# Reordering the plan stage and the stage between attention and experts in a fused layer

**Trace summary.** How to read it: one execution, slowest core, us unless ns; L and a number is a source line. 1 busy time by engine, 2 the same in 40 slices (tenths; PEclk the granted TensorE clock), 3 DMA queues, 4 the chain that set the end, 5 groups by cost and what they waited for, 6 DMA issues and landing times.

```text
span 322.7 us, 6461 instructions
## 1 busy us (share of the span) xinstructions
PE 267.4 (83%) x1943; PEld 134.4 (42%) x1947; DVE 180.3 (56%) x434; ACT 227.5 (71%) x364; POOL 84.1 (26%) x137
## 2 busy tenths in 40 slices
PE   2689966997989898989898989896776987999940
PEld 1555634221212121212122222225565977999930
DVE  4798956245363535353545453536698526777713
ACT  3448725798999999999999999982587413555510
POOL 8893311211010101010101010403028735444430
PEclk9999978999999999999999999999899997999995
DMA  7999690010101010101010000179801135111014
GB/s 200 364 399 402 235 189 3 4 43 12 28 12 28 12 28 12 28 12 28 17 24 19 22 22 18 26 260 346 119 12 41 52 88 165 37 35 33 27 41 186
DMA packets 29012, 29.31 MB, mean 91 GB/s; under 512 B 15342, under 2 KB 22914, under 8 KB 28865
## 3 DMA queue, kind: packets, MB, share of 16 engines
q1 hardware_dynamic: 27536, 26.21, 27.2%
q0 software_dynamic: 1456, 2.86, 2.9%
HBM read 21.62 MB, written 7.45 MB: 90 GB/s over the span
## 4 chain that ended last, share of the span: by engine, by line
PE 38%; issue 17%; ACT 16%; DVE 14%; POOL 6%; DMA 5%; DVEq 1%; SPq 1%; ACTq 1%; POOLq 1%
PE bank L1352 11%; ACT w2T L1054 9%; PE bank L1467 7%; PE bank L1334 6%; PE bank L1475 4%; ACT arenaB L1054 3%; POOL qS L393 2%; DVE arenaC L553 2%; PE bank L1485 2%; DVE arenaB L941 1%; PE bank L1240 1%; ACT w1T L1080 1%; ACT w2T L1080 1%; DMA keys_in<-kparts_dram 1%; DMA x_sb<-in_x_dram 1%
## 5 line engine op out<-in xcount | busy, mean ns | idle before, releaser
L741 DVE TENSOR_TENSOR arenaA<-bank,arenaA 128x512 f32<-128x512 f32 x80 | 55.2, 690 | 77.1 <-PE bank L1352 77.0
L1054 ACT ACTIVATE arenaB<-bank 128x1024 f32<-128x1024 f32 x80 | 77.4, 1021 | 4.1 <-PE bank L1334 2.1
L1054 ACT ACTIVATE w2T<-bank 128x1024 f32<-128x1024 f32 x80 | 76.6, 1030 | 3.7 <-PE bank L1334 3.2
L1334 PE MATMUL bank<-qS,keys 64*128 64x512 bf16 x328 | 62.5, 386 | 11.7 <-ACT w2T L1054 7.3
L1334 PEld LDWEIGHTS bank<-qS,keys 64*128 64x128 bf16 x328 | 15.6, 93 | 98.7 <-ACT w2T L1054 51.6
L1087 ACT ACTIVATE mask_u<-bank,arenaB 128x128 f32<-128x128 f32 x92 | 26.1, 369 | 34.9 <-PE bank L1467 34.9
L1352 PE MATMUL bank<-arenaB,vcur 128*32 128x512 f32 x320 | 42.6, 604 | 2.5 <-DVE vcur L734 2.2
L1352 PE MATMUL bank<-w2T,vcur 128*32 128x512 f32 x320 | 42.6, 605 | 0.2 <-DVE arenaA L741 0.2
L418 POOL CAST keep<-flags 128x1 f32 x11 | 2.1, 188 | 139.6 <-DVE arenaC L653 138.0
L1467 PE MATMUL bank<-arenaB 128*128 128x128 f32 x184 | 26.6, 291 | 2.8 <-DVE arenaB L933 2.3
L1475 PE MATMUL bank<-arenaB,mask_u 128*128 128x128 f32 x184 | 25.4, 283 | 0.7 <-ACT mask_u L1087 0.7
(11 more groups left out here) (317 smaller groups left out, 350.4 us busy)
## 6 DMA issues: line engine op xcount, KB each, us to landing
mask_u<-in_L_ffn_w_dram SPq DMA_DIRECT2D x2, 2048.0 KB, 10.4
mask_u<-in_mask_BxSxS_bk_dram SPq DMA_DIRECT2D x6, 560.5 KB, 12.5
ctx_sb<-in_ctx_dram SPq DMA_DIRECT2D x3, 768.0 KB, 13.3
qS<-qparts_dram SPq DMA_DIRECT2D x4, 448.0 KB
mask_u<-in_mask_BxSxS_bk_dram SPq DMA_DIRECT2D x6, 240.0 KB, 10.8
keys_in<-kparts_dram SPq DMA_DIRECT2D x40, 32.0 KB
mask_u<-in_mask_BxSxS_bk_dram SPq DMA_DIRECT2D x1, 1121.0 KB, 8.1
qparts_dram<-arenaA SPq DMA_DIRECT2D x2, 512.0 KB, 7.8
```

The costliest lines, as they stand in the source:

```text
L741: nc.vector.tensor_tensor(a, bank[:, 4 + k % 2, :], a, ALU.add).then_inc(s["ac"], 1)
L1054: nc.scalar.activation(probs[u % 8], bank[:, 2 * (u % 2):2 * (u % 2) + 2, :].rearrange("p a b -> p (a b)"), ACT.Exp, scale=SCALE).then_inc ...
L1334: last = mm(bank[:, 2 * (u % 2) + a, :], keys[rows, g, :], qS[rows, g, cols], start=not hides, stop=True, tile_position=(64 * a, 0))
```

**Old kernel.**

- median of three runs: 326.3 us
- profiled execution, its span: 324.42 us, 322.7 us
- start to the first exponential of the loop: 57.41 us
- last value products end, sums begin to be turned: 218.95 us
- start of the first scatter of rows, first product of a tile loaded back: 239.79 us, 268.32 us
- busy ACT, PE: 227.5 us (71%), 267.4 us (83%)
- busy shares in 218.9 to 230.6 us: PE 8.76, DVE 6.85, ACT 3.15 us of 11.70

**Reference program.**

```python
# S, D, H = 1024, 128, 16; context of 6404 rows; E, F = 8, 512; top 2 experts
xn = layernorm(x)
q, k, v = heads(xn @ Wq.T + bq), heads(ctx @ Wk.T + bk), heads(ctx @ Wv.T + bv)
scores = where(mask, lowest, q @ k.T / sqrt(8))          # mask: 1024 x 6404
x = x + (softmax(scores) @ v) @ Wo.T + bo
xn2 = layernorm(x)
p, e = top_k(softmax(xn2 @ gate_w.T), 2)
x = x + sum over the two e of p * (gelu(xn2 @ w1[e] + b1[e]) @ w2[e] + b2[e])
```

**Change tried.** The last context chunk goes ahead of the second mask sums; the bound's steps are put between those of the key parts; the first key projection reads the tile from the context itself; the accumulator is zeroed by ACT in place of GpSimd. After the loop, the sums are turned in four quarters by products that write only the nine columns used of each 32, and 10 of the 16 expert weight blocks are turned and copied between the quarters. `FIRST` is 5 in place of 4. The core of the diff:

```diff
-FIRST = 4
+FIRST = 5
-XS_CUTS = [(FIRST, 6), (0, FIRST), (6, 12), (12, 18), (18, NT)]
+XS_CUTS = [(FIRST, 8), (0, FIRST), (8, 13), (13, 18), (18, NT)]
...
 # DVE, plan stage
             ors(1, 1, QT)
+            numbers(1)
             key_flags(0)
-            numbers(1)
+            key_flags(1)
             dve.wait_ge(s["kn_ps"], 8)
...
 # PE, plan stage
-                if c == 12:
+                if c == CHUNKS + 1:
                     pe.wait_ge(s["kb_sb"], 1)
...
-                    keep_busy(bank[:, 2, :], 7)
+                    keep_busy(bank[:, 2, :], 2)
                     key_sums(1)
-                if c == 13:
+                    keep_busy(bank[:, 7, :], 1)
                     plan_counts()
-                if c == 14:
-                    plan_places()
...
-            keep_busy(bank[:, 7, :], 4)
-            project(0, s["cb"], s["kv"], True)
+            pe.wait_ge(s["plan_ready"], 1)
+            tile0 = pe.value_load(plan[0:1, 0:1], min_val=0, max_val=T - 1)
+            pe.wait_ge(s["cc_sb"], CHUNKS)
+            mm(b6[:, P:2 * P], wk_turned[:, :], ctx_sb[:, bass.ds(tile0, 1), :]...).then_inc(s["k_first"], 1)
...
 # PE, after the loop
             pe.wait_ge(s["ac"], n * 8 + 2)
             pe.wait_ge(s["vc"], n + 1)
-            sums_turn(0)
-            sums_turn(1)
...
+            for qd in range(4):
+                sums_turn(qd)
+            expert_weights(0, 4)
+            for qd in range(4):
+                pe.wait_ge(s["u_dve"], 5 * qd + 5)
+                for t in range(2 * qd, 2 * qd + 2):
+                    last = nc.tensor.transpose(bank[:, qd, (t % 2) * P:(t % 2 + 1) * P], ctxq[:, t, :], ident[:, :])
                 last.then_inc(s["cq_ps"], 1)
+                if qd < 3:
+                    expert_weights(4 + 2 * qd, 5 + 2 * qd)
+                pe.wait_ge(s["cq_sb"], qd + 1)
+                for t in range(2 * qd, 2 * qd + 2):
+                    last = mm(bank[:, (4, 5, 0, 1)[qd], ...], ctxqT[:, t * P:(t + 1) * P], wo_x, start=True, stop=True)
                 last.then_inc(s["at_ps"], 1)
-            keep_busy(b6, 12)
-            pe.wait_ge(s["x2s"], 4)
+                if qd < 3:
+                    expert_weights(5 + 2 * qd, 6 + 2 * qd)
+            expert_weights(10, 12)
...
 # ACT, after the loop
             nc.scalar.preload_act_table(ACT.Sqrt)
-            for hf in range(2):
-                act.wait_ge(s["cq_ps"], hf + 1)
-                nc.scalar.activation(ctxqT[:, 512 * hf:512 * hf + 512], bank[:, hf, :], ACT.Copy).then_inc(s["cq_sb"], 1)
...
+            act.wait_ge(s["xs_fill"], 16 * len(SPARE))
+            expert_weights(0, 4)
+            context_turned(0)
+            expert_weights(4, 6)
+            context_turned(1)
+            expert_weights(6, 8)
+            context_turned(2)
+            expert_weights(8, 10)
+            squares2(0, 2, 2)
+            context_turned(3)
+            squares2(2, 4, 2)
+            squares2(4, 6, 4)
+            squares2(6, 8, 6)
             act.wait_ge(s["sqrt2"], 1)
             nc.scalar.activation(ln[:, 1, :], ln[:, 0, :], ACT.Sqrt).then_inc(s["gtexp"], 1)
             nc.scalar.preload_act_table(ACT.Exp)
             act.wait_ge(s["gt"], GATE_STEPS)
             nc.scalar.activation(soft, soft, ACT.Exp).then_inc(s["gtexp"], 1)
-            act.wait_ge(s["xs_fill"], 16 * len(SPARE))
-            for k in range(16):
...
+            expert_weights(10, 16)
```

More of the change, by code:

```diff
@@ L234, in build @@
                  "gt gtexp gxr gmid rdy gT_ps gT_sb hps hact yps yacc b2ps outs vinit sp_at pool_at dve_at pe_at hs "
-                 "qn_ps kn_ps bd bd_ps bd_sqrt bd_row kones sqr cc_ps cc_sb kk_ps wk_sb own y_gated xs_fill fill rows scat T_ps T_sb stg rank_ps slot tile_tab acc0 acc1 fin tconst s2 bias kzero kb_sb qk_rows qk_ps qk_sb m_qc qsqr rowkey pick k0_ps "
+                 "qn_ps kn_ps bd bd_ps bd_sqrt bd_row kones sqr cc_ps cc_sb kk_ps wk_sb own y_gated xs_fill fill rows scat T_ps T_sb stg rank_ps slot tile_tab acc0 acc1 fin tconst s2 bias k_first kb_sb qk_rows qk_ps qk_sb m_qc qsqr rowkey pick k0_ps "
                  "kc m_kc").split()
@@ L297, in key_rows @@
                 sp.sem_inc(s["sp_at"], 1)
-                sp.wait_ge(copied, i + 1)
+                sp.wait_ge(copied, i + 1 - first)
                 sp.sem_inc(s["sp_at"], 1)
@@ L393, in _ @@
                 nc.gpsimd.memset(qS[64 * w:64 * w + 8, :, :].bitcast(F32), BF16_ONES).then_inc(s["qzero"], 1)
-            for w in range(2):
-                nc.gpsimd.memset(keys_in[64 * w:64 * w + 8, :, :].bitcast(F32), 0.0).then_inc(s["kzero"], 1)
-                pool.wait_ge(s["kzero"], w + 1)
+                pool.wait_ge(s["qzero"], w + 1)
             nc.gpsimd.memset(vcur[:, :, :], 0.0).then_inc(s["vinit"], 1)
@@ L403, in _, with tile_in @@
             nc.gpsimd.tensor_copy(qparts[:, 1, :], qres).then_inc(s["q_sb"], 1)
[L404 to L413, removed]
+            def tile_in(place, cb, projected, before, values=False, first=False):
                 tile = pool.value_load(place, min_val=0, max_val=T - 1)
-                pool.wait_ge(projected, before)
+                if not first:
+                    pool.wait_ge(projected, before)
                 if values:
-                    pool.wait_ge(s["vn"], before)
+                    if not first:
+                        pool.wait_ge(s["vn"], before)
                     nc.gpsimd.tensor_copy(keep[:, :], flags[:, 0, bass.ds(tile, 1)]).then_inc(s["kp"], 1)
@@ L426, in mask_tile @@
                 nc.gpsimd.tensor_copy(mbf[:, :, :], mask_u8[:, :, bass.ds(tile * P, P)]).then_inc(s["m_mb"], 1)
+            pool.wait_ge(s["plan_ready"], 1)
+            pool.wait_ge(s["kb_sb"], 1)
+            pool.wait_ge(s["cc_sb"], CHUNKS)
+            tile_in(plan[0:1, 0:1], s["cb"], s["kv"], 0, True, True)
+            nc.gpsimd.memset(s2row[:, :], float(S2)).then_inc(s["s2"], 1)
+            n = pool.value_load(plan[0:1, 64:65], min_val=1, max_val=T)
+            pool.wait_ge(s["bias"], 1)
+            nc.gpsimd.tensor_copy(keys_in[:, :, :].rearrange("p g k -> p (g k)"), shift_col[:, :].broadcast_to([P, G * P])).then_inc(s["bias"], 1)
             pool.wait_ge(s["gen_ready"], 1)
@@ L564, in key_flags @@
                 c0, c1 = MASK_CUTS[b]
-                sums = bank[:, 3, c0:c1]
+                sums = bank[:, 3 - b, c0:c1]
                 dve.wait_ge(s["ks_ps"], b + 1)
@@ L613, in _ @@
             nc.vector.tensor_copy(plan[0:1, 0:64], pb[0:1, 64:128]).then_inc(s["plan_ready"], 1)
[L615 to L616 removed]
+            nc.vector.tensor_reduce(norms[:, 1:2], bank[0:H, 2, 2 * P:4 * P], axis=AX.X, op=ALU.max).then_inc(s["bd"], 1)
+            dve.wait_ge(s["bd"], 5)
+            nc.vector.tensor_tensor(norms[:, 2:3], norms[:, 0:1], norms[:, 1:2], ALU.mult).then_inc(s["bd"], 1)
             dve.wait_ge(s["cc_sb"], CHUNKS)
[L618 to L619 removed]
+            nc.vector.tensor_reduce(csT[:, :], csums, axis=AX.X, op=ALU.add).then_inc(s["cs_sb"], 1)
             nc.vector.tensor_scalar(bound[:, 4:5], pb[0:1, 8:9], 0.5, None, ALU.is_lt).then_inc(s["pl_sb"], 1)
@@ L654, in parts @@
                                                bvk[:, :].rearrange("p (h d) -> p h d", d=HD), ALU.mult, ALU.add).then_inc(s["vn"], 1)
-            parts(0)
+            def parts(i):
+                key_parts(i, s["kv"], i + 1, s["kch"])
+                value_parts(i)
             dve.wait_ge(s["bd_ps"], 2)
-            nc.vector.tensor_reduce(bound[:, 0:1], bank[0:1, 3, P:P + H], axis=AX.X, op=ALU.max).then_inc(s["bd"], 1)
+            nc.vector.tensor_reduce(bound[:, 0:1], bank[0:1, 2, 0:H], axis=AX.X, op=ALU.max).then_inc(s["bd"], 1)
+            kt = b6[:, P:2 * P]
+            dve.wait_ge(s["k_first"], 1)
+            nc.vector.tensor_scalar(kparts[:, 0, :], kt, qk_col[:, 1:2], None, ALU.add).then_inc(s["kch"], 1)
             dve.wait_ge(s["bd_sqrt"], 1)
             nc.vector.tensor_scalar(bound[:, 2:3], bound[:, 1:2], BOUND / SCALE, None, ALU.is_le).then_inc(s["bd"], 1)
+            dve.wait_ge(s["kch"], 1)
+            nc.vector.scalar_tensor_tensor(kres[:, 0, :], kt, qk_col[:, 1:2], kparts[:, 0, :], ALU.add, ALU.subtract).then_inc(s["kch"], 1)
             dve.wait_ge(s["bd"], 8)
@@ L780, in _, with normalise @@
             dve.sem_inc(s["dve_at"], 1)
-            for hf in range(2):
[L784 to L794, removed]
+            def normalise(qd):
+                dve.wait_ge(s["u_ps"], qd + 1)
+                U = bank[:, qd, :].rearrange("p (t c) -> p t c", c=256)[:, :, 0:H * (HD + 1)].rearrange("p t (h c) -> p t h c", c=HD + 1)
+                c0 = 5 * qd
+                flag, weight, inv = (after[:, 5120 + 64 * k:5120 + 64 * k + 2 * H].rearrange("p (t h) -> p t h", h=H) for k in range(3))
+                tmp = after[:, 5312:5312 + 2 * D].rearrange("p (t h c) -> p t h c", h=H, c=HD)
+                cq = ctxq[:, 2 * qd:2 * qd + 2, :].rearrange("p t (h c) -> p t h c", c=HD)
```

(159 more changed lines are left out.)

127 lines of the change are left out of this document (59 added, 68 removed).

**Outcome.** Change in run time: +2.6%.

The changed kernel takes 332.5 us (median of ten runs, 331.48 to 336.4), the kernel before 325.43 us (median of the ten runs beside it). The ratio is 1.0263, with a 95% interval from 1.0208 to 1.0317: slower by 2.6%. The ratio is that of the means of the fast runs (two of the ten runs before, 329.34 and 329.84 us, were slow), so it is not the quotient of the two medians. The profiled execution of the changed kernel took 335.48 us, 3 us above the median; it has a long late wait, read in the last experiment, that may be part of that.

The account below looks back on a forecast made before the run. The prediction took latency chains, not busy engines, to bound the kernel where the change acts. It summed 326.3 - 3.5 + 10 - 2.1 = 330.7 us, plus 1 us for a lowered clock: 331.7 us, range 326 to 337 us.

Parts of the forecast that it names:

- The first stage: Ahead of the loop: 1.5 us off mask sums to plan, 2 us off plan to first exponential; 3.5 us gained.
- The stall on the preset: Behind the loop: ACT waits for `xs_fill` before its first weight copy, stalling to about 232.5 us.
- The copies behind it: After the stall: ten weight copies, four quarter copies, two squares and hand-offs between two banks, about 9 us in all.
- The product and the join: After the last quarter's copy: they add 1.3 us, so x is joined at about 243 us.
- The dense turn: Behind the loop: no cost in the sum; if the preset lands soon, quarters and dense sums gain 2 us.
- the rival forecast: Behind the loop: preset lands soon after its end, quarters and dense sums gain 2 us; 319 us; faster by over 1%: 0.13.
- The fifth built tile: Behind the join: one loaded tile less gives back 2.1 us.
- The slack: At the loaded tiles: the scatter had about 1.5 us of slack, leaving 10 us of the 11 to 12 us delay.
- The clock: After the stall: a lowered clock costs 1 us.
- The sum: Whole kernel: 326.3 - 3.5 + 10 - 2.1 = 330.7 us, plus 1 us for the clock: 331.7 us.

Follow-up runs that it names:

- the last experiment: Four tiles built on the chip in place of five, loads of the others cut as before, against the changed kernel: 331.3 us, ratio 1.0209.

**Why the prediction was right.**

**The cause.** The change made the kernel slower because, behind the attention loop, ACT waits, ahead of its first copy of expert weights, until the preset of the slots in DRAM has read its source, which lies where some of these copies go; and the change put the first ten copies, with this wait, ahead of and between the copies of the turned context, on which everything later rests. In the changed kernel's trace ACT sat idle for 14.01 us until that transfer had landed, and x was joined 26.5 us after the loop in place of 12.3 us. Right behind that wait stood a second delay of the change: the sums, turned by products that write only nine of 32 columns, took PE 9.77 us in place of 3.71 us. With the preset's wait moved behind ten copies the kernel took 327.87 us in place of 332.5 us; with the sums turned whole as well, 322.62 us, and x was joined 19.6 us after the loop. Of these 9.9 us, 6.9 us show at the join. The rest is not shown run by run; behind the last scatter of rows the changed kernel's profile is 4.9 us longer, with a wait of 3.41 us for a scatter of results. With everything behind the loop as before it took 319.87 us, so that part cost 12.6 us, against 5.6 us that the first stage (all that lies ahead of the loop's end) gave (325.43 less 319.87).

**The first stage: 3.5 us forecast, 4.6 us in the trace of the changed kernel, 5.6 us in the run with this stage alone.** The plan came 1.25 us earlier (1.5 forecast) and the first exponential 1.88 us sooner after it (2 forecast). The forecast took the loop to stay as it is and so left out 1.46 us: by the chain of waits, the second tile's keys no longer hold the loop's first tile. The runs of this stage alone were 1.9% faster than before (ratio 0.9812, 0.9739 to 0.9885).

**The stall on the preset: right, and 1 us too short.** The forecast had ACT wait for the preset before its first weight copy, until 13.5 us after the loop by the traffic of the transfers; ACT started 14.5 us after it.

**The copies behind it: 9 us forecast, 10.7 us measured.** They are ten weight copies, four copies of the turned context, squares and hand-offs, from ACT's first copy at 228.84 us to the end of the last quarter's copy at 239.57 us. The weight copies took 0.60 us each between the quarters, where 0.5 us were read from copies that ran back to back. The product and the join took 1.3 us, as forecast.

**The dense turn: wrong.** Turning the sums by products that write only the used columns was taken as a small gain, with no cost in the sum; the rival forecast, 319 us if the preset came soon enough, rested on that. Without the preset's wait in front the time was 327.87 us, and 322.62 us with the sums turned whole as well: the turn is 6 us longer. The products that write 36 columns loaded their 128 columns of weights no faster than whole transposes did (0.108 us a load against 3.48 us for 32), and the 32 f32 products show 64 loads, more than 0.108 us each once the clock fell. The Trainium skill, page "TensorE: Matmul & The Clock Gate", section "LDWEIGHTS (loading the stationary operand)", sets a load's time by its columns alone, about the columns over 1.2 in ns; for 128 columns that makes 107 ns, an estimate by that formula. The trace agrees at a granted clock of 1.00 (0.108 us) and not at 0.50 (0.178 us).

**The fifth built tile: 2.1 us forecast, none measured in the times.** With four tiles built on the chip in place of five the kernel took 331.3 us, with five 332.5 us, and the intervals of their ratios overlap. In the traces the tile does save about 2.5 us from the last scatter to the end (58.3 us with five built and the sums turned by whole transposes, 60.8 us with four built). The forecast left out what five scatters of results in a row do to the buffer of the first loaded tile: in the changed kernel's profile DVE waited 3.41 us for it.

**The slack: 1.5 us forecast, 3.0 us in the traces.** From the last scatter to the end it was 63.8 us with the first stage alone and 60.8 us with the whole change and four tiles built, so 3.0 us of the delay at the join came back there.

**The clock: 1 us forecast, not measured by itself.** The granted clock was 0.50 from 219 to 232 us.

**The sum: luck in the size.** The forecast, 331.7 us, lost 8.9 us behind the loop (10 us, less 2.1 us for the tile, and 1 us for the clock) and won 3.5 us ahead of its end. Measured were 12.6 us and 5.6 us, and the kernel before took 325.43 us in place of 326.3 us. The errors of 3.7, 2.1 and 0.9 us cancel but for about 0.7 us. The missing cost of the dense turn did not show because the turn was hidden behind the preset. The direction and the wait that decided it, ACT's for the preset, were not luck.

What stays open: with both delays gone the kernel (322.62 us) is still 2.7 us above the first stage alone (319.87 us). x is then joined 19.6 us after the loop in place of 12.1 us, and the stretch from the last scatter to the end gives 5.6 us of that back (58.2 us in place of 63.8 us). The wait for the weights' load and the ten weight copies ahead of or between the quarters lie ahead of that join, but no run took them apart. Open too is how often the changed kernel has the 3.41 us wait.

**What to carry to other kernels.**

When work is moved to an idle stretch, its waits move along: a wait that had been met at the old place (the preset's traffic ended at about 232.5 us, its wait stood at 235.96 us) can be the last one at the new place, and an engine that runs in order carries it to everything behind. Read from the transfers' traffic when a buffer is really free, before the work goes ahead of that time. Delays that lie behind one another have to be removed together: with the preset's wait moved x was joined 3.2 us sooner, with the sums turned whole 0.4 us, with both 6.9 us (4.6, 2.6 and 9.9 us in the kernel's time).

**What had not been expected of the hardware.**

Turning 128x128 f32 blocks by products with 36 columns was slower than whole transposes: 9.77 us for 32 blocks against 3.71 us. PE was busy for the whole 2.70 us from 218.30 to 221.00 us with these loads and products, and the granted clock still fell, from 1.00 through 0.61 to 0.50; in the kernel before, and in the changed one with the sums turned whole, it stayed at 1.00 through the 32 transposes.
